# Later value products, earlier output weights, and a new order at the start of the feed-forward part, in an attention and feed-forward layer on eight cores

### Which function is being tuned?

```python
# x: [2, 4096, 2048]; 16 query heads, 4 key/value heads, head size 128, hidden 8192
q, k, v = rmsnorm(x @ Wq), rmsnorm(x @ Wk), x @ Wv
scores = where(causal, (q @ k.T) * 128 ** -0.5, lowest)      # per head, 4 heads share one k, v
out = (softmax(scores) @ v) @ Wo + x
x = layernorm(x + out)
gated = silu(x @ w_gate.T) * (x @ w_up.T)
x = layernorm(x + gated @ w_down.T)
```

### Which lines change?

Value products stand 10, 11, 13 or 14 score blocks behind the end of their unit, for units of 1, 2, 3 or 4 chunks. The output weights of heads 8 to 11 are loaded from block 368 on, into two further staging buffers, and the later loads are spread anew. The last seven sums of rows lie in another place (112 KB on), so they wait for the end of the output projection and the second set of weight sums no longer waits for their transposes. ScalarE and VectorE make their first weight sums ahead of the last row tile's sums, and VectorE makes two row sums of the last tile that GpSimd made.

```diff
@@ -27,7 +27,8 @@
 P_SLOTS = 15
 PT_SLOTS = 8
 Q_START, Q_END = 0, 546
-PV_LAG = 10
+
+PV_LAG = {1: 10, 2: 11, 3: 13, 4: 14}
 
 
 class Plan:
@@ -63,7 +64,8 @@
         self.pv_at = []
         b = 0
         for u in range(self.NU):
-            b = max(b, self.blk[2 * self.q0[u + 1] - 1] + PV_LAG)
+            lag = PV_LAG[self.q0[u + 1] - self.q0[u]]
+            b = max(b, self.blk[2 * self.q0[u + 1] - 1] + lag)
             for q in range(self.q0[u], self.q0[u + 1]):
                 late = [m for m in range(self.NM) if self.blk[m] >= b]
                 self.pv_at.append(late[0] if late else self.NM)
@@ -142,10 +144,10 @@
     linv = small("linv", [128, 4, 2], 672)
     cst = small("cst", [128, 4], 704)
 
-    wost = [at(f"wost{i}", [128, D], F32, o * KB) for i, o in enumerate((32, 40, 128, 136))]
+    wost = [at(f"wost{i}", [128, D], F32, o * KB) for i, o in enumerate((32, 40, 128, 136, 96, 104))]
 
     yrow = [at(f"yrow{i}", [128, 1024], F16, (208 + 2 * i) * KB) for i in range(4)]
-    ylast = [at(f"ylast{i}", [128, 1024], F16, 2 * i * KB) for i in range(7)]
+    ylast = [at(f"ylast{i}", [128, 1024], F16, (112 + 2 * i) * KB) for i in range(7)]
     yT = [at(f"yT{i}", [128, 8, 512], F16, o * KB)
           for i, o in enumerate((32, 40, 48, 56, 128, 136, 144))]
     f = at("f", [128, NT, D], F32, 152 * KB)
@@ -194,7 +196,7 @@
         sem(n) for n in ("s_mm", "mn", "ex", "nm_ok", "f_ok", "pd", "ls", "comb", "sc",
                          "pv_mm", "z_cp"))
     pt_in = [sem(f"pt_in{i}") for i in range(PT_SLOTS)]
-    wo_in = [sem(f"wo_in{i}") for i in range(4)]
+    wo_in = [sem(f"wo_in{i}") for i in range(6)]
     wo_c, wo_b, woB_free, r_ev, bn, ag, l_ln, l_r, l_n, y_f, t_a, t_v, t_g = (
         sem(n) for n in ("wo_c", "wo_b", "woB_free", "r_ev", "bn", "ag", "l_ln", "l_r", "l_n",
                          "y_f", "t_a", "t_v", "t_g"))
@@ -595,7 +597,7 @@
 
 
     def wo_slot(k):
-        return k % 2 if k < 8 else k % 4
+        return 4 + k % 2 if k < 4 else k % 2 if k < 8 else k % 4
 
     def wo_count(k):
 
@@ -604,6 +606,8 @@
     def load_wo(k, j):
 
         if k < 2:
+            SE.wait_ge(q_pc, 64)
+        elif k in (4, 5):
             SE.wait_ge(pv_mm, pl.q0[48])
         elif k in (10, 11):
             SE.wait_ge(q_pc, 88 + 4 * (k - 10))
@@ -622,10 +626,11 @@
         wq_at[3, c + 8] = pl.pc_at[late[0] + c] + 1
 
 
-    WO_AT = [456, 460] + [468 + 8 * k for k in range(8)] + [532, 538, 546, 552, 558, 564]
+    WO_AT = [368, 372, 390, 408, 456, 460, 478, 494, 508, 520, 532, 538, 546, 552, 558, 564]
     lo_at = [min(m for m in range(NM) if pl.blk[m] >= b) + 1 for b in WO_AT]
-    lo_at[0] = max(lo_at[0], pl.pv_at[pl.q0[48] - 1] + 1)
-    lo_at[1] = max(lo_at[1], lo_at[0])
+    lo_at[0] = max(lo_at[0], pl.pc_at[63] + 1)
+    lo_at[4] = max(lo_at[4], pl.pv_at[pl.q0[48] - 1] + 1)
+    lo_at[5] = max(lo_at[5], lo_at[4])
 
     def scalar_attn():
         for m in range(NM + 5):
@@ -669,6 +674,8 @@
                 GP.wait_ge(q_pc, 93 + (2 * (k - 8) + 1) // 4)
             else:
                 GP.wait_ge(q_pc, 64)
+            if k >= 4:
+                GP.wait_ge(wo_c, 4)
             GP.wait_ge(wo_in[wo_slot(k)], 64 * wo_count(k))
             h = (8 + k) % 16
             GP.tensor_copy(wo16[h // 4][:, h % 4, :], wost[wo_slot(k)][:]).then_inc(wo_c, 1)
@@ -750,7 +757,7 @@
         Q.wait_ge(y_f, 2 * g + 1 if i == 0 else 2 * g + 2)
         o = 7 * (g // 2) + i
         if g >= 6:
-            Q.wait_ge(woB_free, 1)
+            Q.wait_ge(wo_b, 32)
         elif o >= 4:
             Q.wait_ge(y_tr[o % 4], 16 * (o // 4))
 
@@ -764,6 +771,9 @@
             SE.dma_start(f[:, g, :], xq_d[ROW[g]]).then_inc(xf_in[g], 16)
         for g in range(NT):
             p = g % 2
+            if g == 7:
+                scalar_weights(0, 4)
+                scalar_weights(0, 3)
             SE.wait_ge(ag, g + 1)
             SE.activation(lnl[:, p:p + 1], mv[:, p, 1:2], ACT.Ln, bias=cst[:, 2:3],
                           scale=1.0).then_inc(l_ln, 1)
@@ -808,6 +818,8 @@
                 VE.tensor_tensor(y_out(g, 1)[:], f[:, g, 1024:2048], f[:, g, 0:1024],
                                  op=OP.subtract).then_inc(t_v, 1)
             else:
+                if g == 7:
+                    vector_weights(0, 5)
                 y_ready(VE, g, 3)
                 VE.tensor_tensor(y_out(g, 3)[:], f[:, g - 1, 0:1024], f[:, g, 1024:2048],
                                  op=OP.add).then_inc(t_v, 1)
@@ -815,17 +827,20 @@
                 VE.tensor_tensor(y_out(g, 4)[:], f[:, g, 0:1024], f[:, g, 1024:2048],
                                  op=OP.subtract).then_inc(t_v, 1)
 
-    def gpsimd_y(g):
-        y_ready(GP, g, 5)
-        GP.tensor_tensor(y_out(g, 5)[:], f[:, g - 1, 1024:2048], f[:, g, 1024:2048],
-                         op=OP.add).then_inc(t_g, 1)
-        y_ready(GP, g, 6)
-        GP.tensor_tensor(y_out(g, 6)[:], f[:, g - 1, 0:1024], f[:, g, 0:1024],
-                         op=OP.add).then_inc(t_g, 1)
+                if g == 7:
+                    y_sums(VE, t_v, g)
+
+    def y_sums(Q, ready, g):
+        y_ready(Q, g, 5)
+        Q.tensor_tensor(y_out(g, 5)[:], f[:, g - 1, 1024:2048], f[:, g, 1024:2048],
+                        op=OP.add).then_inc(ready, 1)
+        y_ready(Q, g, 6)
+        Q.tensor_tensor(y_out(g, 6)[:], f[:, g - 1, 0:1024], f[:, g, 0:1024],
+                        op=OP.add).then_inc(ready, 1)
 
     def gpsimd_wo():
         for g in (1, 3, 5):
-            gpsimd_y(g)
+            y_sums(GP, t_g, g)
 
 
 
@@ -871,8 +886,7 @@
         if n == 0:
             Q.wait_ge(wo_b, 32)
         elif n == 1:
-            for i in range(7):
-                Q.wait_ge(yl_tr[i], 16)
+            Q.wait_ge(woB_free, 1)
         else:
             Q.wait_ge(m_mm, 7 * (n - 1))
 
@@ -885,6 +899,20 @@
 
     def count_g(n, i):
         return {2: 1, 1: 2, 7: 3, 6: 4}[i] if n == 0 else 3 * n + {1: 2, 7: 3, 6: 4}[i]
+
+    def scalar_weights(n, i):
+
+        landed(SE, (n, 1 if i == 4 else 0))
+        place_free(SE, n)
+        SE.copy(flat(w_of(n, i)), a_of(n)[3 if i == 4 else 0]).then_inc(l_a, 1)
+
+    def vector_weights(n, i):
+
+        a11, a12, a21, a22 = a_of(n)
+        landed(VE, (n, 0 if i == 5 else 1))
+        place_free(VE, n)
+        x, y = (a11, a12) if i == 5 else (a21, a22)
+        VE.tensor_tensor(flat(w_of(n, i)), x, y, op=OP.add).then_inc(l_v, 1)
 
     def sync_wo_ffn():
         def load(i):
@@ -913,8 +941,8 @@
             for i in sums:
                 if i in (0, 2):
                     SY.wait_ge(t_a, 2 * a + 1 + i // 2)
-                elif i in (1, 3, 4):
-                    SY.wait_ge(t_v, 3 * a + {1: 1, 3: 2, 4: 3}[i])
+                elif i in (1, 3, 4) or a == 3:
+                    SY.wait_ge(t_v, 3 * a + {1: 1, 3: 2, 4: 3, 5: 4, 6: 5}[i])
                 else:
                     SY.wait_ge(t_g, 2 * a + i - 4)
                 o = 7 * a + i
...
@@ -1040,8 +1062,6 @@
                 SE.wait_ge(gated, 4 * (n // 2 - 1) + q + 1)
             SE.activation(gsil[q][:], ps[:, bank, :], ACT.Silu).then_inc(silu, 1)
 
-        weights(0, 4)
-        weights(0, 3)
         SE.preload_act_table_set(SILU_SET)
         for n in range(NMAT):
             SE.wait_ge(m_mm, done(n, 4))
...
@@ -1219,8 +1230,8 @@
 
         weights(0, 2)
         weights(0, 1)
-        gpsimd_y(7)
         weights(0, 7)
+        GP.wait_ge(t_v, 14)
         weights(0, 6)
         for n in range(1, NMAT):
             for i in (1, 7, 6):
```

More of the change, by code:

```diff
@@ L1022, in scalar_ffn @@
     def scalar_ffn():
[L1023 to L1027, removed]
         def cast_down(w):
@@ L1051, in scalar_ffn @@
             if n + 1 < NMAT:
-                weights(n + 1, 4)
-                weights(n + 1, 3)
+                scalar_weights(n + 1, 4)
+                scalar_weights(n + 1, 3)
             if 3 <= n:
@@ L1093, in vector_ffn @@
     def vector_ffn():
[L1094 to L1100, removed]
         def gate(n, q, bank, i):
@@ L1127, in add @@
                                         accum_out=s12[:, tt, 0, do:do + 1]).then_inc(f_add, 1)
-        weights(0, 5)
         for n in range(NMAT):
@@ L1138, in vector_ffn @@
             if n + 1 < NMAT:
-                weights(n + 1, 5)
+                vector_weights(n + 1, 5)
             sums(0, 1)
             if n + 1 < NMAT:
-                weights(n + 1, 2)
+                vector_weights(n + 1, 2)
             VE.wait_ge(m4_cp, n + 1)
```

### What does the profiler show before the change?

The page is one execution under the profiler, slowest core; times in us unless marked ns, Lnnn a source line. Parts: engine busy times, 40 slices in busy tenths (PEclk is TensorE's granted clock), DMA queues, the critical chain, the costliest instruction groups (busy, mean ns, idle before and its releaser), DMA issues.

```text
span 2522.6 us, 35776 instructions; the slowest of 8 cores (2489.9 to 2522.6 us)
## 1 busy us (share of the span) xinstructions
PE 2335.6 (93%) x10048; PEld 1065.6 (42%) x10048; DVE 1571.4 (62%) x2315; ACT 939.3 (37%) x2037; POOL 641.8 (25%) x228
## 2 busy tenths in 40 slices
PE   8999988888888897778969999999999999999997
PEld 3444434434433443334424444444444444444443
DVE  1132236766666776574677667667767667667666
ACT  0053345555554554441023333333333323323335
POOL 0000000000000001121165445445445445445442
PEclk9999999999999999978989999999999999999999
DMA  9756466778867769996365544544544454454453
GB/s 300 240 121 185 132 134 133 161 151 169 159 134 160 152 133 196 189 189 184 88 192 186 185 165 151 183 168 151 179 172 151 174 177 150 170 181 151 166 186 134
DMA packets 441726, 421.20 MB, mean 167 GB/s; under 512 B 377536, under 2 KB 377792, under 8 KB 410176
## 3 DMA queue, kind: packets, MB, share of 16 engines
q1 hardware_dynamic: 407408, 335.55, 47.5%
q10 hardware_dynamic: 34128, 83.38, 12.4%
HBM read 319.23 MB, written 8.39 MB: 130 GB/s over the span
## 4 chain that ended last, share of the span: by engine, by line
PE 74%; DMA 8%; DVE 7%; SPq 5%; issue 4%; ACT 1%; ACTq 0%; DVEq 0%
PE ps L1004 30%; PE ps L951 17%; PE ps L401 9%; DMA pt<-pr 8%; SPq L692 5%; PE ps L391 4%; PE ps L475 4%; PE ps L710 4%; DVE nst L503 3%; PE ps L459 3%; PE ps L440 2%; DVE pr L546 1%; ACT jnk L1076 1%; PE ps L439 0%; ACT pr L576 0%
## 5 line engine op out<-in xcount | busy, mean ns | idle before, releaser
L1004 PE MATMUL ps<-yT,lw 128*128 128x512 f16 x3584 | 849.4, 381 | 19.7 <-ACT lw L1027 12.0
L1218 POOL TENSOR_TENSOR lw<-fst,fst 128x1024 f16<-128x1024 f32 x192 | 569.7, 2994 | 601.9 <-PE ps L1004 589.8
L1004 PEld LDWEIGHTS ps<-yT,lw 128*128 128x128 f16 x3584 | 351.5, 98 | 449.2 <-issue 31.6
L951 PE MATMUL ps<-wd,gated 128*128 128x512 f16 x2048 | 511.6, 379 | 2.7 <-DVE gated L1110 1.5
L503 DVE TENSOR_REDUCE nst<-ps 128x1 f32<-128x1024 f32 (+1 forms) x320 | 356.6, 1115 | 226.7 <-PE ps L440 225.5
L576 ACT ACTIVATE pr<-ps,nst 128x1024 f16<-128x1024 f32 (+1 forms) x320 | 329.7, 1030 | 376.1 <-DVE nst L503 373.9
L1123 DVE SCALAR_TENSOR_TENSOR f<-ps,f 128x512 f32<-128x512 f32 x480 | 330.7, 689 | 165.6 <-PE ps L951 154.0
L475 PE MATMUL ps<-wqh,xqr 128*128 128x512 f32 x768 | 405.7, 621 | 4.2 <-DMA xqr<-xqt 4.2
L674 POOL CAST wo<-wost 128x2048 f16<-128x2048 f32 x16 | 30.4, 1904 | 1113.1 <-DMA wost<-wo 1092.0
L951 PEld LDWEIGHTS ps<-wd,gated 128*128 128x128 f16 x2048 | 199.7, 98 | 246.3 <-issue 6.9
L459 PE MATMUL ps<-pt,kvt 128*128 128x256 f16 (+3 forms) x1152 | 153.9, 278 | 92.7 <-DMA pt<-pr 89.0
(11 more groups left out here) (91 smaller groups left out, 1592.8 us busy)
## 6 DMA issues: line engine op xcount, KB each, us to landing
fst<-wg SPq DMA_DIRECT2D x64, 1024.0 KB, 6.8
fst<-wd SPq DMA_DIRECT2D x64, 1024.0 KB, 9.6
fst<-wu SPq DMA_DIRECT2D x62, 1024.0 KB, 6.8
xqr<-xqt ACTq DMA_DIRECT2D x96, 256.0 KB, 3.4
stg<-xT ACTq DMA_DIRECT2D x20, 1024.0 KB, 6.1
wost<-wo ACTq DMA_DIRECT2D x64, 256.0 KB, 4.5
stg<-xT SPq DMA_DIRECT2D x12, 1024.0 KB, 11.4
wqh<-wq ACTq DMA_DIRECT2D x48, 256.0 KB, 4.7
```

The lines of the kernel that those rows point to most:

```text
L951: i = TE.matmul(ps[:, 4 + n % 4, :], gatedT[4 * (e % 2) + j][:, c0:c0 + 128], w[:, j, :], start=(j == 0), stop=(j == 3))
L1004: mm = TE.matmul(ps[:, bank, :], w_of(n, i)[:, c, :], yT[Y_OF[i]][:, c, :], start=(first and c == 0), stop=(c == 7), skip_group_check=not ...
L1218: GP.tensor_tensor(flat(w_of(n, i)), x, y, op=op).then_inc(l_g, 1)
```

### What were the times without the change?

| what | value |
|---|---|
| profiled execution: its own time | 2523.63 us |
| its span, slowest core (core 5) | 2522.6 us |
| spans of all cores | 2489.9 to 2522.6 us |
| granted TensorE clock, core 5 | 0.975 |
| TensorE busy | 2335.6 us (93%) |
| VectorE, ScalarE, GpSimd busy | 62%, 37%, 25% |
| first and last start of a value product | 360.4 and 1160.1 us |
| first start of a feed-forward product (L1004) | 1276.8 us |
| attention's scores and fillers end, output projection begins | about 1150 us |

### What was predicted before the run?

TensorE's one stream was taken to bound the kernel. Attention's 59 us less 9 plus 4 for the clock made 54, the feed-forward start 7: 2532 - 54 - 7, about 2470 us, 2438 to 2505 in 8 of 10 cases.

### Did it help?

Change in run time: -3.8%.

| what | before | after |
|---|---|---|
| median of all timed runs | 2522.74 us (2507.95 to 2743.08, 4 runs) | 2421.38 us (2417.61 to 2428.97, 4 runs) |
| profiled execution, span of the slowest core | 2522.6 us (core 5) | 2427.9 us (core 4) |
| granted TensorE clock of that core | 0.975 | 0.986 |
| first score product to first output product | 340.7 to 1150.4 us | 340.5 to 1065.8 us |
| first feed-forward product | 1276.8 us | 1185.0 us |

The ratio is 0.9621, 95% interval [0.9552, 0.9689]: faster by 3.8%, or some 95 us, where 2532 - 54 - 7 had been forecast. In some executions, whatever the kernel, the cores of a die ran at a lower granted clock and longer; the ratios leave the clearly longer ones out, and in three profiled executions further down (the new start of the feed-forward part alone, half of the added lag, more lag) the undisturbed cores are read.

What follows compares the result with a forecast made beforehand.

Steps and rivals of the forecast that it cites:

- 2532 - 54 - 7: Whole kernel: 2532 us before, less 54 us in attention and 7 us at the feed-forward start, about 2470 us.
- TensorE's stream bounds the kernel in attention and stands still mostly for transposed probabilities: Attention: value products wait 89.0 us for transposed probabilities in 61 waits, none over 4.0 us.
- 3 or 4 blocks of lag, 4.1 to 5.5 us, outweigh a wait of at most 4.0 us: Attention, long units: at about 1.37 us a block, the added lag exceeds the longest wait; nearly all 89.0 us could go.
- a DMA share of 0.99 meant a full set of DMA engines: Attention, 950 to 1050 us: transposes run behind full DMA engines; only the output weights moved ahead give room.
- The output weights that were to make room there: Crowded end of attention: 4 MB of output weights move ahead, 20 us of DMA time at 200 GB/s.
- two thirds of the 89.0 us or 59 us: Attention: the part of the value products' waits for transposes counted as saved, 59 us of 89.0 us.
- 9 us would come back as waits for exponentials: Attention: with fewer stalls, scores wait more for their exponentials, then 29.1 us; 9 us taken off the gain.
- the clock would give 4 us: Attention: 4 us added to the gain for the clock, which stood at 0.93 while TensorE idled.
- the start of the feed-forward part gives 7 us: Feed-forward start: some 6 us at the first product and 5.1 us behind VectorE, of which 7 us are counted.
- held buffers and early loads could make it slower: Attention: held transposed buffers queue transposes and exponentials, loads at block 368 slow transposes; about 2590 us, chance of slower 0.05.

### Why the direction was right and the gain was larger than forecast

The main cause of the outcome is the larger lag of the value products, and through it two gains: fewer waits, and less time at half clock. With the lags changed alone the kernel took 0.9672 of the time before, 82 us less; with everything but the lags changed it took 0.9948, 13 us less. The whole change measured 0.9621, about 95 us; the forecast was 54 + 7 us, 2470 us with a lower bound of 2438, and the measured 2421 us lie below that bound. Some 34 of the 49 us between forecast and result are gain that the forecast missed. The rest is its starting point: it subtracts from 2532 us, while the three runs of the kernel before that the ratio counts (2507.95, 2513.29, 2532.19 us) average 2518.

- **That TensorE's stream bounds the kernel in attention and stands still mostly for transposed probabilities: right.** Attention gave 84.6 of the 94.7 us between the two profiled spans. The wait for transposes fell from 89.0 to 33.3 us on the slowest core.
- **That 3 or 4 blocks of lag, 4.1 to 5.5 us, outweigh a wait of at most 4.0 us: right as a mechanism.** With half of the added blocks the waits were about 38 us, with the full lags 25, with two or three more blocks for the longer units 12. They did not vanish with the full lags. One reason can be worked out, though no run isolates it: in a faster stream a block lasts less, 1.37 us before (789 / 576) and then 1.23 us (706 / 576). So 14 blocks are 17.2 us where 10 were 13.7, which is 3.5 us more and not 5.5, and 11 blocks for units of two chunks are no more than the old 10 (an estimate).
- **That a DMA share of 0.99 meant a full set of DMA engines: wrong as a ceiling, right in that the crowded end would give less.** The changed kernel ran attention at 0.91 where it had been at 0.80, and a stretch of it at 1.13 and 222 GB/s. With the lags alone the waits for transposes fell from 48 to 7 us up to 900 us, but only from 36 to 17 us behind it, where a transpose took 5.1 us from issue to landing and not 3.7. The output weights that were to make room there gave nothing with the old lag: moved alone they measured 1.0011 [0.9981, 1.0041]. The term itself, two thirds of the 89.0 us or 59 us, came out near the mark (56 us on the slowest core, 65 in the median core), in part by luck, as its reason holds only in part.
- **That 9 us would come back as waits for exponentials: wrong.** They were 29.1 and 25.7 us (score products) and 18.3 and 18.0 us (mask products). All waits of attention together fell from 140 to 76 us in the median core, 64 us, and from 144 to 87 us on the slowest, 57 us, where 59 less 9 had been forecast. In later runs on one chip they were 131 us with all of the change but the lag and 76 us with the lags alone, so 55.
- **That the clock would give 4 us: wrong, and this is the step that failed by the largest factor.** Time at half clock (1.2 and not 2.4 GHz) in attention fell from 87 to 43 us from the slowest core before to the slowest after, and from 57 to 25 us in the median, which is worth about half of it: 22 and 16 us. The matmuls show it directly, the query products going from 621 to 607 ns and the score products from 395 to 389 ns in the mean, and TensorE's busy time in attention from 665.0 to 638.0 us. The forecast added its 4 us from the 0.93 of one stretch of 100 us; the granted clock of the whole of attention was 0.95. Over 810 us that is 81 us at half clock, read off two digits, and so up to 40 us of loss that stood in the profile before.
- **That the start of the feed-forward part gives 7 us: about right.** In the traces the gap before the first product went from 12.0 to 6.8 us and the next stretch from 65.5 to 62.9 us, 7.8 us together. The kernel before with this new order alone measured 0.9962 [0.9934, 0.9991], 9.5 us (2.3 to 16.6). The product no longer waits for ScalarE's weight copy but for the transpose of the last rows.
- **That held buffers and early loads could make it slower: did not happen.** In the changed kernel the queue of the transposes waited in attention for VectorE's work, on the slowest core 129 us, and at most 0.4 us per core for TensorE to free a buffer. Even with three more blocks of lag for the long units attention took 705 us, as with the lags alone (706 us). The waits for transposes fell by a further 13 us, but the others grew by 7 us and the time at half clock went from 31 to 38 us.

In short: 54 us forecast for attention against 82 measured (85 between the slowest cores); all waits gave 55 to 64 us in place of 50, the clock 16 to 22 in place of 4. The failed step is the term for the clock, sized from one stretch of attention; the 9 us taken off for returning waits are the second. What stays open is a remainder of some 5 us that neither waits nor clock hold (622 to 617 us of work), and why the clock recovered as far as it did.

### What carries over to other kernels?

Where an in-order stream stalls in many short waits for one pipeline, compare the longest wait with what one more step of distance gives, counted in the steps of the faster stream. Here ten blocks were too few for the units of 3 and 4 chunks; whether one larger constant for all units would have done as well was not run. Price the stalls twice, once as waits and once as half of the time at the lower clock, over the whole stage and not over one stretch of it. A DMA share near 1 is no proof of a full set of engines: here such a stretch went on to 1.13, and moving 4 MB out of it, with the old lag, gained nothing. Move the loads in a run of their own before pricing the room that they leave.

### What did the runs show of the hardware that was not expected?

- TensorE stood at half clock for 87 us of attention on a core whose waits were many and short: 144 us in all, of them 89.0 us for transposes in 61 waits with none over 4.0 us. With the change it was 43 us on the slowest core and 18 us on the best. Before, in the 50 us in which TensorE was busy for only 30.10 us, the granted clock was 0.75:

```profile
1100.00:1150.00 50.00, 30.10 (x131) 14.31 (x130) 35.51 (x63) 24.41 (x63) 9.56 (x5) 0.75 0.99 208
```

- The DMA share of a window can stand above 1: 1.13 at 222 GB/s in the changed kernel. With the lags alone it was 1.07 at 217 GB/s from 900 to 1050 us, and there a transpose landed 5.1 us after its issue in the median and not 3.7 us.
